# An adaLN block with a Mamba-2 mixer and a LoRA mixture on 8 cores: modulation columns on VectorE, an own order for the last two steps

## Chip, cores and metric

The kernel runs on 8 NeuronCores of one Trainium2 chip. The metric is the device time in microseconds of the slowest core. The cores don't talk to each other: each computes 256 of the 2048 output tokens (a batch row of 512 tokens is shared by two cores).

## The reference

```python
mod = (silu(c) @ wmod).reshape(4, 6, 1, 512)          # sa, ca, ga, sb, cb, gb
ga, gb = sign(g) * max(|g|, 0.25)                      # for both gates
h = layernorm(x) * (1 + ca) + sa
x = x + ga * attn(h)
h = layernorm(x) * (1 + cb) + sb
x = x + gb * ffn(h)

# attn: a Mamba-2 mixer. x is (4, 512, 512), 128 heads of 64, 8 groups, state 128
proj = h @ in_proj_w.T                                 # gate 8192 | x 8192, B 1024, C 1024 | dt 128
xBC = silu(causal_conv4(xBC) + conv_b)
dt = softplus(dt + dt_bias); dA = -exp(A_log) * dt
y = ssd(x, B, C, dA, dt) + D * x                       # intra-chunk part, inter-chunk part
g = y * silu(gate); g = rmsnorm_per_group(g) * norm_w
out = g @ out_w.T

# ffn: base + LoRA of the two best of 8 experts
w = top-2 of softmax(h @ W_router.T), renormalised
out = h @ W_base.T + b_base + 2 * sum_e w_e * (h @ A_e.T) @ B_e.T
```

## The kernel before

Everything is one program with a queue of instructions per engine, written out by hand; semaphores (`wait_ge`, `then_inc`) are the only link between the queues, and each engine works strictly in its own order. That order is what the change edits, for the most part.

**Tiles.** A core holds 256 prefix tokens (two tiles of 128, masked to zero on cores that own the first half of a row) and its own 256 tokens (`MT` = 2 tiles). The projection works on blocks of 128 channels: group g has `NA` = 10 blocks (B, C and eight x blocks), 80 in all. fp32 operands are split into an fp16 high and low part and a product is made of three fp16 matmuls (`three`, L512 to L514). Weights come as 512 KB pieces ("x", "g" for gate, "o" for output) into five `raw` buffers; ScalarE makes the high half (`split_hi`, L795) and VectorE the low half (`split_lo`, L368).

**Stages.** A lead normalises x, computes hT (the modulated LayerNorm output, transposed), the dt chain, and the first 12 blocks. Then come `NT` = 16 steps: step T has group g = T // 2 and own tile m = T % 2. A step projects five blocks ahead (`project`), convolves them (`tap0` on ScalarE, three `tap` on VectorE, `silu` on ScalarE), transposes them back (`x_transposes`, evacuated by `x_evac` or `x_weigh`), makes two gate halves (`gate`, `gate_silu`), the scores and decays of the next tile (`scores`, `decay_arg`, `decay`, `weigh`, `s_head`, `s_rest`), the intra and inter parts of y (`intra`, `inter`, `y_inter`, `y_sum`, `y_all`), and finishes the tile before (`norm`, `g_transposes`, `gT_head`, `gT_rest`, `out_product`). Projections end with step 13, so the steps 14 and 15 have fewer operations. Behind them stands the feed-forward part: two tiles with LayerNorm, transposes, router and LoRA product, base product, top-2 routing on VectorE, and the output.

**Modulation.** `MOD` = (0, 1, 2, 5, 3, 4) is the order of the six 512x512 chunks of wmod, loaded in turn into the space of `wo_hi` and `wo_lo` by `load_wmod(n)`. Chunks 0 and 1 (shift and scale of the first LayerNorm) and 3 and 4 (of the second; n = 4 and 5) are wanted as columns, so `modulation(n)` makes 16 outputs of one column from 32 matmuls with one moving column (L686). Chunks 2 and 5, the gates, are wanted as rows (L682, eight matmuls). silu(c) is made from a tanh and two VectorE operations. `modulation(0)` stands ahead of the LN transposes (L696), `modulation(1)` behind them, (2) and (3) in the middle and at the end of the lead, (4) and (5) in step 0. ScalarE makes all of hT (L981 to L984).

**Banks.** Three PSUM banks go round for projections and gates (`wait_bank`): a block waits until the block or gate three places ahead has been evacuated; gate(T,1) waits for `gate_silu(T,0)`. `obank` holds the output product and, before, the modulation; `sbank`, `ybank`, `xbank`, `gbank` have one user at a time.

**The end.** `out_product(T)` waits for both halves of gT and, in even steps, for all four weight splits. Behind `out_product(15)` TensorE does, for both tiles, transposes, router, base product, and then the LoRA products; ScalarE makes the eight columns of both tiles ahead of the first exp; VectorE does both tiles' norm ahead of the first routing.

## Time and profile before

| | us |
|---|---|
| median of 3 runs (645.94 to 648.01) | 646.71 |
| the profiled execution | 644.69 |
| its span on the slowest core (core 1) | 643.0 |
| spans of the eight cores | 637.0 to 643.0 |

| engine | busy us | share of the span | instructions |
|---|---|---|---|
| TensorE, matmul | 585.8 | 91% | 3332 |
| VectorE | 525.3 | 82% | 789 |
| ScalarE | 503.4 | 78% | 887 |
| GpSimd | 341.4 | 53% | 283 |

The page gives shares over the whole span; a stage has its own limits, which are read from busy time by stage and from the timelines. In a timeline row the figures are the start and the length in us (for merged rows the length of the group), the line, the operation, its operands (output, arrow, inputs, buffer numbers left out), shapes and count, and in brackets the idle time ahead of it on its engine and who ended it. A row's length includes the pipeline, so that neighbours overlap a little; the distance from start to start is what an operation costs in its queue. PEclk is the granted TensorE clock, 1.00 being 2.4 GHz and 0.50 being 1.2 GHz.

### The profile page before, as it was taken

The page shows a single profiled execution, that of the slowest core. Times are in us where ns is not written, and L with a number is a line of the kernel's source. Part 1 is how long each engine was busy: PE and PEld are TensorE (multiplying, and loading weights), DVE is VectorE, ACT ScalarE, POOL GpSimd, SP SyncE. Part 2 cuts the span into 40 slices and gives each one's busy share as a digit, 9 for nine tenths or more (in the row PEclk, how much of TensorE's full clock was granted, in tenths as well). Part 3 has the DMA queues.
Part 4 walks back from the last instruction along what each step waited for, and adds up shares of the span by engine and source line. Part 5 has one row for each costly group of instructions (what it writes and reads, how often), then busy time and mean ns, then how long its engine had stood idle before and what let it go on. Part 6 is the DMA issues. An engine that isn't in the chain of part 4 may idle for free.

```text
span 643.0 us, 9831 instructions; the slowest of 8 cores (637.0 to 643.0 us)
## 1 busy us (share of the span) xinstructions
PE 585.8 (91%) x3332; PEld 310.3 (48%) x3332; DVE 525.3 (82%) x789; ACT 503.4 (78%) x887; POOL 341.4 (53%) x283
## 2 busy tenths in 40 slices
PE   1879989969999999999999999999999999788885
PEld 1824536525554545454555555554555455344332
DVE  4069974698989898989898989898989898867645
ACT  1099887488979897989899898989898979759412
POOL 1000336446485848584858485848583958485210
PEclk9999997879999999999999999999999999889779
DMA  8423586245353536453533545434534443092000
GB/s 243 147 80 130 167 259 200 66 127 157 107 189 92 168 92 180 107 164 98 167 130 132 131 140 156 132 132 130 165 133 132 130 132 95 6 268 76 1 1 33
DMA packets 26211, 83.47 MB, mean 130 GB/s; under 512 B 3121, under 2 KB 3761, under 8 KB 26034
## 3 DMA queue, kind: packets, MB, share of 16 engines
q1 hardware_dynamic: 25314, 82.25, 42.1%
q10 hardware_dynamic: 848, 0.60, 0.4%
q8 instruction: 27, 0.44, 0.3%
q14 instruction: 22, 0.18, 0.1%
HBM read 82.18 MB, written 0.66 MB: 129 GB/s over the span
## 4 chain that ended last, share of the span: by engine, by line
ACT 26%; issue 20%; DVE 19%; PE 17%; POOL 14%; DMA 2%; SPq 0%; ACTq 0%; POOLq 0%; DVEq 0%
ACT dec L887 6%; DVE wo_lo L368 5%; DVE z L1109 5%; PE bank L686 4%; ACT z L811 3%; PE bank L512 3%; PE bank L513 3%; PE bank L514 3%; POOL g_sb L1559 3%; ACT s_hi L904 2%; POOL s_lo L375 2%; ACT wo_hi L795 2%; POOL xdt L1534 2%; ACT L895 2%; DMA wo_hi<-in_wmod 2%
## 5 line engine op out<-in xcount | busy, mean ns | idle before, releaser
L1109 DVE SCALAR_TENSOR_TENSOR z<-bank,conv_c,z 128x511 f32<-128x511 f32 (+3 forms) x240 | 171.2, 716 | 27.4 <-ACT z L811 24.8
L512 PE MATMUL bank<-hT_hi,wx_hi 128*128 128x512 f16 (+1 forms) x320 | 118.1, 369 | 4.0 <-DVE z L1109 2.7
L513 PE MATMUL bank<-hT_lo,wx_hi 128*128 128x512 f16 (+1 forms) x320 | 117.9, 368 | 0.0
L514 PE MATMUL bank<-hT_hi,wx_lo 128*128 128x512 f16 (+1 forms) x320 | 117.9, 368 | 0.0
L375 POOL TENSOR_TENSOR s_lo<-dec,s_hi 128x1024 f16<-128x1024 f32 x28 | 59.9, 2140 | 108.3 <-ACT s_hi L904 108.3
L887 ACT ACTIVATE dec<-dec,cols 128x128 f32<-128x128 f32 x256 | 77.9, 389 | 3.3 <-DMA dec<-cum_dram 3.3
L826 ACT ACTIVATE z<-z 128x512 f32<-128x512 f32 x64 | 40.2, 628 | 44.1 <-DVE z L1109 44.0
L1534 POOL TENSOR_TENSOR xdt<-xall,cols 128x512 f32<-128x512 f32 x32 | 34.3, 1071 | 65.8 <-DVE pw L1412 60.2
L1545 POOL TENSOR_TENSOR xdt_lo<-xdt,xdt_hi 128x512 f16<-128x512 f32 x32 | 46.8, 1461 | 38.4 <-ACT xdt_hi L912 38.4
L811 ACT ACTIVATE z<-bank,conv_c 128x512 f32<-128x512 f32 x80 | 59.5, 747 | 3.1 <-PE bank L514 3.1
L512 PE MATMUL bank<-wo_hi,gT_hi 128*128 128x512 f16 x128 | 51.0, 398 | 5.6 <-DVE wo_lo L368 4.1
L368 DVE SCALAR_TENSOR_TENSOR wx_lo<-raw,wx_hi 128x1024 f16<-128x1024 f32 x40 | 55.1, 1380 | 1.0 <-ACT wx_hi L795 1.0
L1182 DVE TENSOR_TENSOR dec<-dec,sc 128x1024 f32<-128x1024 f32 x32 | 49.2, 1538 | 4.6 <-ACT dec L895 4.6
L368 DVE SCALAR_TENSOR_TENSOR wo_lo<-raw,nw,wo_hi 128x512 f16<-128x512 f32 x64 | 52.5, 870 | 0.0
L512 PEld LDWEIGHTS bank<-hT_hi,wx_hi 128*128 128x128 f16 x320 | 31.4, 98 | 42.0 <-DVE z L1109 10.1
L513 PE MATMUL bank<-wo_lo,gT_hi 128*128 128x512 f16 x128 | 51.2, 400 | 0.0
L512 PE MATMUL bank<-wg_hi,hT_hi 128*128 128x512 f16 x128 | 51.0, 398 | 0.0
L513 PE MATMUL bank<-wg_lo,hT_hi 128*128 128x512 f16 x128 | 50.8, 397 | 0.0
L514 PE MATMUL bank<-wo_hi,gT_lo 128*128 128x512 f16 x128 | 50.8, 397 | 0.0
L514 PE MATMUL bank<-wg_hi,hT_lo 128*128 128x512 f16 x128 | 50.5, 395 | 0.0
L540 PE MATMUL bank<-ident,z 128*128 128x128 f32 x256 | 39.3, 277 | 11.1 <-DVE xall L1129 9.8
L382 POOL TENSOR_TENSOR g_sb<-g_sb,sg 128x512 f32<-128x512 f32 x28 | 38.3, 1368 | 19.2 <-DVE g_sb L1165 19.2
(193 smaller groups left out, 1357.9 us busy)
## 6 DMA issues: line engine op xcount, KB each, us to landing
raw<-in_w SPq DMA_DIRECT2D x104, 512.0 KB, 5.9
dec<-cum_dram SPq DMA_DIRECT2D x32, 512.0 KB, 6.2
wo_hi<-in_wmod SPq DMA_DIRECT2D x6, 512.0 KB, 8.7
wo_lo<-in_wmod SPq DMA_DIRECT2D x6, 512.0 KB, 10.0
xall<-in_x SPq DMA_DIRECT2D x4, 256.0 KB, 4.4
wg_hi<-in_wb SPq DMA_DIRECT2D x1, 1024.0 KB, 12.6
z<-gate_dram SPq DMA_DIRECT2D x2, 256.0 KB, 14.1
z<-in_x SPq DMA_DIRECT2D x2, 256.0 KB, 13.9
```

The source lines that it names most:

```text
L368: ins = V.scalar_tensor_tensor(lo, r, scale, hi, op0=ALU.mult, op1=ALU.subtract)
L375: e.tensor_tensor(s_lo[:, h, :], dec_buf(T, h), s_hi[:, h, :], ALU.subtract).then_inc(slo_done, 1)
L512: mm(out_ap, ah, bh, start=(k == 0), stop=False)
L513: mm(out_ap, ah, bl, start=False, stop=False)
L514: last = mm(out_ap, al, bh, start=False, stop=(k == n_k - 1))
L811: A(z[:, n % NZ, 0:w], proj[pos % NPB][:, 0:w], ACT.Identity, bias=conv_b(g, j), scale=conv_w(g, j, 3)).then_inc(tap0_done, 1)
L826: A(dst, z[:, n % NZ, lo:w], ACT.Silu).then_inc(xc_done, 1)
L887: r = A(dk, dk, ACT.Relu, bias=minus_cum[:, k:k + 1])
L1109: V.scalar_tensor_tensor(z[:, n % NZ, s:w], proj[pos % NPB][:, 0:w - s], conv_w(g, j, 3 - s), z[:, n % NZ, s:w], op0=ALU.mult, op1=ALU.add ...
L1182: V.tensor_tensor(dv, dv, sc[:, T % 2, :].unsqueeze(1).to_broadcast([P, HH, P]), ALU.mult).then_inc(s_done, 1)
L1534: G.tensor_tensor(hview(xdt[:, h, :], HP), half(main_x(g, m), h), heads(col(T, 1, h), HP), ALU.mult).then_inc(xdt_done, 1)
L1545: G.tensor_tensor(xdt_lo[:, h, :], xdt[:, h, :], xdt_hi[:, h, :], ALU.subtract).then_inc(xlo_done, 1)
```

## The change

- The six chunks of wmod are laid out on the host as they lie in SBUF; chunks 0, 1, 3 and 4 are transposed. A row of c is loaded a second time, broadcast to all partitions (`silu_row`), by ScalarE's queue. ScalarE's Silu replaces the tanh form.
- `mod_columns(n)` on VectorE makes the columns of chunks 0, 1, 3, 4: one product with an accumulated output for each of the four columns. TensorE keeps only the two rows, `modulation(2)` ahead of project(0) and `modulation(3)` behind project(1). Columns of n = 4 and 5 are made in the middle of the lead.
- `h_full` and the high half are separate operations; ScalarE makes h_full for k = 0 and 2, VectorE for 1 and 3.
- Loads, lead orders and step orders of all engines are rewritten. In a step: inter ahead of the x transposes; scores ahead of intra; tap0(s) ahead of x_evac; s_head(T,1) behind decay_arg and x_head; gate_silu(T,0) behind silu(s), norm and heads_of(1); on VectorE prefix_state, tile_state and y_all one or two places later; on GpSimd x_rest(T,1) behind x_dt(T+1,0) and gated(T,0) behind scale_state(T,1).
- `out_product` is divided into `out_half(T, h)`, each piece waiting for its own weight split.
- The last two steps and the feed-forward part have an own order on every engine (`tail`). The first tile's transposes and router stand between the two halves of the last output product, its routing ahead of the second tile's norm; a table load for exp is put ahead (`exp_table`).

```diff
             def load_wmod(n):
-                wait_pos(sp, modps_done, n - 1)
+                if n in (2, 3):
+                    sp.wait_ge(modc_done, n - 1)
+                if n in (4, 5):
+                    sp.wait_ge(modps_done, n - 3)
@@ sync, lead
                 load_piece(PRO_PIECES[1])
+                load_wmod(2)
                 load_piece(PRO_PIECES[2])
                 load_piece(PRO_PIECES[3])
+                load_wmod(3)
+                load_wmod(4)
                 load_piece(PRO_PIECES[4])
+                load_wmod(5)
@@ sync, the last two steps
+            def tail():
+                load_dec(NT - 1, 0)
+                load_dec(NT - 1, 1)
+                end_loads(NT - 2)
+                last_pieces(NT - 2)
@@ tensor, step
                 project(s)
+                inter(T, 0)
                 x_transposes(s - LAG)
-                inter(T, 0)
                 gate(T, 0)
-                if T == 0:
-                    modulation(4)
...
                 project(s + 1)
+                scores(T + 1)
                 intra(T, 0)
-                scores(T + 1)
@@ tensor, lead
+                for k in range(KT):
+                    ln_transposes(k)
+                dt_product()
+                modulation(2)
                 project(0)
                 project(1)
+                modulation(3)
                 project(2)
@@ tensor, end of tail()
+                g_transposes(NT - 1, 0)
+                g_transposes(NT - 1, 1)
+                out_half(NT - 1, 0)
+                ffn_transposes(0)
+                ffn_router(0)
+                out_half(NT - 1, 1)
+                ffn_base(0)
+                ffn_transposes(1)
+                ffn_turn(0)
+                ffn_router(1)
+                ffn_base(1)
+                ffn_lora(0)
+                ffn_turn(1)
+                ffn_lora(1)
@@ scalar, step
                 silu(s - 1)
+                tap0(s)
                 x_evac(s - LAG)
                 squares(T - 1, 1)
-                tap0(s)
                 heads_of(0)
-                s_head(T, 1)
-                x_evac(s + 1 - LAG)
                 decay_arg(T + 1, 0)
                 x_head(T, 1)
+                s_head(T, 1)
                 tap0(s + 1)
+                silu(s)
+                norm(T - 1)
+                x_evac(s + 1 - LAG)
+                heads_of(1)
                 gate_silu(T, 0)
-                norm(T - 1)
-                silu(s)
-                heads_of(1)
                 tap0(s + 2)
@@ scalar, tail(), first part
+                decay_arg(NT - 1, 0)
+                squares(NT - 3, 1)
+                s_head(NT - 2, 1)
+                norm(NT - 3)
+                gate_silu(NT - 2, 0)
...
+                squares(NT - 2, 1)
+                decay(NT - 1, 1)
+                split_hi(LAST_O[0])
+                x_head(NT - 1, 1)
+                norm(NT - 2)
@@ vector
+            def mod_columns(n):
+                w = wmod_sb[n % 2]
+                for c in range(KT):
+                    if c % 2 == 0:
+                        dve.wait_ge(wmod_ld[n % 2][c // 2], 16 * (n // 2 + 1))
+                    k = MOD[n] * KT + c
+                    r = V.scalar_tensor_tensor(w[:, c, :], w[:, c, :], 1.0, silu_row, op0=ALU.mult, op1=ALU.mult, accum_out=mod_sb[:, k:k + 1])
+                r.then_inc(modc_done, 1)
@@ vector, lead
+                x_norm()
+                dtw_low()
+                mod_columns(0)
+                mod_columns(1)
+                mod_scale()
+                h_full(1)
+                conv_scale()
+                h_low(0)
+                h_full(3)
...
                 tap(0, 1)
-                split_lo(dve, V, PRO_PIECES[2])
+                dt_log1p(2)
                 tap(0, 2)
                 tap(0, 3)
-                dt_log1p(2)
...
                 split_lo(dve, V, PRO_PIECES[3])
+                mod_columns(4)
                 tap(3, 3)
                 tap(4, 1)
+                norm_scale()
                 tap(4, 2)
                 tap(4, 3)
                 tap(5, 1)
+                mod_columns(5)
@@ gpsimd, step
                 scale_state(T, 0)
-                gated(T, 0)
                 y_sum(T, 1)
                 scale_state(T, 1)
+                gated(T, 0)
                 gated(T, 1)
```

## Rows read from the trace of the kernel before

**Rows 1.** Busy time by stage: each engine's us and count, clock, DMA share, GB/s
```profile
core 1: us, PE busy (x) PEld busy (x) DVE busy (x) ACT busy (x) POOL busy (x), PEclk, DMA share, GB/s
40.90:90.50 49.60, 46.70 (x224) 22.19 (x224) 44.69 (x65) 44.32 (x68) 8.73 (x7) 1.00 0.60 183
91.00:129.40 38.40, 36.00 (x210) 21.68 (x209) 23.05 (x33) 24.95 (x44) 19.64 (x15) 0.87 0.43 136
129.40:138.20 8.80, 3.17 (x16) 1.49 (x17) 8.73 (x17) 6.91 (x13) 0.75 (x1) 0.82 0.04 9
376.80:408.60 31.80, 31.32 (x190) 16.22 (x188) 30.03 (x43) 28.05 (x48) 21.95 (x17) 1.00 0.49 130
408.60:442.60 34.00, 33.18 (x199) 17.36 (x200) 30.51 (x46) 30.85 (x58) 21.47 (x19) 1.00 0.43 147
561.60:609.50 47.90, 40.35 (x231) 19.76 (x230) 32.62 (x42) 30.36 (x55) 26.58 (x26) 0.86 0.39 116
609.50:622.10 12.60, 9.52 (x35) 4.02 (x34) 4.16 (x8) 1.19 (x2) 0.55 (x1) 0.73 0.01 1
622.10:643.00 20.90, 13.77 (x47) 6.72 (x45) 13.00 (x38) 5.33 (x15) 3.05 (x3) 0.93 0.07 25
```

**Rows 2.** Timeline of TensorE in the lead
```profile
13.37 6.95 PE L686 MATMUL bank<-silu_c,wo_hi 128*128 128x1 f32 x32 [13.37 <-DMA wo_hi<-in_wmod]
...
23.63 6.83 PE L686 MATMUL bank<-silu_c,wo_lo 128*128 128x1 f32 x32
...
40.92 0.39 PE L512 MATMUL bank<-hT_hi,wx_hi 128*128 128x512 f16 x1 [1.21 <-DVE wx_lo L368]
...
57.04 3.59 PE L682 MATMUL bank<-wo_hi,silu_c 128*1 128x512 f32 x8
```

**Rows 3.** Timeline of VectorE in the lead
```profile
14.17 0.69 DVE L1349 SCALAR_TENSOR_TENSOR s_lo<-sg,s_hi 128x512 f16<-128x512 f32 x1
30.49 0.17 DVE L1352 COPY mod_sb<-bank 128x8 f32<-128x8 f32 x1 [15.63 <-PE bank L686]
...
30.90 0.23 DVE L1357 TENSOR_SCALAR mod_pre<-mod_sb,small 128x8 f32<-128x8 f32 x1
...
42.94 0.69 DVE L1373 SCALAR_TENSOR_TENSOR xall<-xall 128x512 f32<-128x512 f32 x1
```

**Rows 4.** Timeline of ScalarE, step 0 and a steady step
```profile
103.66 2.44 ACT L887 ACTIVATE dec<-dec,cols 128x128 f32<-128x128 f32 x8 [3.33 <-DMA dec<-cum_dram]
...
403.98 0.19 ACT L868 ACTIVATION_READ_ACCUMULATOR junk<-g_sb 128x1 f32 x1
```

**Rows 5.** Timeline of TensorE in step 0
```profile
95.60 5.26 PE L686 MATMUL bank<-silu_c,wo_hi 128*128 128x1 f32 x32 [0.87 <-ACT acc L916]
...
111.36 3.87 PE L686 MATMUL bank<-silu_c,wo_lo 128*128 128x1 f32 x32
...
138.23 1.08 PE L540 MATMUL bank<-ident,z 128*128 128x128 f32 x4 [5.66 <-DVE xall L1129]
```

**Rows 6.** Busy time by stage, two us behind the first product of step 0
```profile
100.00:102.00 2.00, 2.00 (x7) 1.48 (x7) 0.00 (x0) 0.32 (x1) 2.00 (x3) 0.50 0.73 145
```

**Rows 7.** Timelines of ScalarE and TensorE in a steady odd step
```profile
410.42 0.58 ACT L859 ACTIVATE sg<-bank 128x512 f32<-128x512 f32 x1
410.90 1.15 ACT L874 ACTIVATE g_sb<-g_sb,rstd 128x1024 f32<-128x1024 f32 x1
411.94 0.63 ACT L826 ACTIVATE z<-z 128x512 f32<-128x512 f32 x1
412.46 1.33 ACT L795 ACTIVATE wo_hi<-raw,nw 128x512 f16<-128x512 f32 x2
...
413.12 0.38 PE L512 MATMUL bank<-wg_hi,hT_hi 128*128 128x512 f16 x1
```

**Rows 8.** Timelines of TensorE, ScalarE and VectorE at the end
```profile
593.23 1.12 PE L560 MATMUL bank<-ident,g_sb 128*128 128x128 f32 x4 [2.83 <-ACT g_sb L874]
...
630.09 1.28 ACT L1089 ACT_TABLE_LOAD   x1
...
631.79 0.16 DVE L1501 RECIPROCAL rt<-rt 128x1 f32<-128x1 f32 x1 [3.07 <-ACT rt L1089]
```

More of the change, by code:

```diff
@@ L490, in step @@
                 piece(T, 6)
-                end_loads(T)
             lead()
-            for T in range(NT):
+            def tail():
[3 more added lines that the diff above has]
+                last_pieces(NT - 2)
+            for T in range(NT - MT):
                 step(T)
+            tail()
             for i in range(MT):
@@ L1067, in lead, with exp_table, ffn_columns @@
                 s_head(0, 0)
-                copy_row(5)
-            act.wait_ge(conv_ready, 1)
-            act.wait_ge(hlo_done, KT)
-            act.wait_ge(dtw_step, 2)
-            lead()
-            for T in range(NT):
-                step(T)
-            squares(NT - 1, 1)
-            norm(NT - 1)
-            for h in range(2):
-                gT_head(NT - 1, h)
-            for i in range(MT):
+            act.dma_start(silu_row, cr_in.partition_broadcast(P)).then_inc(cr_ld, 16)
+            act.dma_start(c_sb[:], c_in).then_inc(c_ld, 16)
+            act.dma_start(small[:, 0:3], small_in).then_inc(small_ld, 16)
+            act.dma_start(wdt_raw, wdt_in).then_inc(wdt_ld, 16)
+            act.dma_start(conv_c[:], conv_in).then_inc(conv_ld, 16)
+            lead()
+            def exp_table():
+                A(mod_pre[:, 0:1], neghalf[:, 0:1], ACT.Exp)
+            def ffn_columns(i):
                 act.wait_ge(fT_done, i + 1)
```

535 lines of the change are left out of this document (345 added, 190 removed).

## The prediction

> **What bounds the kernel now.** I read the page first (TensorE busy for 91% of the span), then busy time by stage, then the timelines of the stages that look loose. The average hides four different stretches, and the table by stage separates them [rows 1]. (a) In the lead (40.9 to 90.5 us) three engines are close together: TensorE 46.70, VectorE 44.69, ScalarE 44.32 of 49.6 us. (b) In step 0 (91.0 to 129.4) only TensorE is full, 36.00 of 38.4; VectorE has 23.05 and ScalarE 24.95, and the granted clock is 0.87. (c) In a steady pair of steps (376.8 to 442.6) TensorE is busy for 64.50 of 65.8 us at clock 1.00: this bounds some 400 us of the span, and an order can win back no more there than the idle 1.3 us of each pair. (d) In the last two steps and the feed-forward end nothing is full: 40.35 of 47.9 us at clock 0.86, then 9.52 of 12.6 at 0.73, then 13.77 of 20.9. The change edits all four, so I make a sum by stage.
>
> **The change part by part. Before the first projection.** The products L686 for chunks 0 and 1 go: 32 matmuls with one moving column each, 6.95 and 6.83 us, on the path before and behind the LN transposes [rows 2]. VectorE idled 15.63 us behind them, from the end of `dtw_low` at 14.86, and `mod_pre` was there at 31.13 [rows 3]. In their place stand eight `scalar_tensor_tensor` of 128x512 with an accumulated output, each over two SBUF operands. The trace has the operation without the accumulation: 0.69 us [rows 3]. Rows overlap their successors (ScalarE's at 411.94 lasts 0.63, the next begins after 0.52 [rows 7]), so 0.58 is the lower end; the upper is 0.69 and the 0.19 us of ScalarE's accumulator read [rows 4], 0.88. I take 0.70, near the row of the same operation: 2.8 us a chunk, ends 2.3 and 3.5. x lands later because 256 KB for the broadcast row of c are loaded beside it: at 147 GB/s for a DMA share of 0.43 [rows 1], so 342 GB/s in full, that is 0.8 us. Then `dtw_low` ends at 15.7, the eight columns at 21.3, and `mod_scale` (two small operations) at 21.8: 9.3 us earlier. Dividing `h_full` over ScalarE and VectorE takes 2 us off the twelve activations of some 0.52 that made hT. But modulation(2), eight fp32 matmuls in 3.59 us [rows 2], now stands ahead of project(0). dt's three-product then runs from some 24 to 29.3, modulation(2) to 33, and project(0) starts at 33 where it started at 40.92 [rows 2]: **8 us earlier**. If x or the chunks land later still, each us is lost one for one.
> The Trainium skill bears on the disputed duration. Its page "Vector Engine (DVE) Microarchitecture Reference", section "Points that are easy to get wrong", says that this kind of instruction halves its throughput with two non-bf16 SBUF sources. The plain form runs over two fp32 SBUF operands in 0.69 us for 512 elements [rows 3], as fast as the trace lets any pass of 512 elements be, so the row doesn't agree for the form without accumulation; no run yet shows it with one.
>
> **The rest of the lead.** VectorE's own work now limits it. It enters 8 us early. Chunks 4 and 5 add 2 x 2.8 us of columns, `norm_scale` 0.2, and one weight split (1.2) has been done before entry. `dt_log1p(2)` is moved ahead of tap(0,2): it waits for tap0(0), copy_row(2), two table loads of 1.28 us [rows 8] and two activations on ScalarE, about 3 us with taps queued behind it, and project(3) behind the taps for its bank. Of the 4.9 us that VectorE idled in this stretch [rows 1] I give back half. That makes -8 + 5.8 - 1.2 + 3.0 - 2.5, so the lead ends **2.9 us earlier**: most of the early gain is spent again. On TensorE the two row products (3.6 us each) only change place. SP's queue gets chunks 2 to 5 ahead of later weight pieces, 1.5 us for each 512 KB at the rate above; the pieces behind are wanted later than that, so nothing. It also frees the load of dec(1,0), for which ScalarE waited 3.33 us behind chunks 4 and 5 [rows 4].
>
> **Step 0.** The products for chunks 4 and 5 (5.26 and 3.87 us) leave TensorE [rows 5]. Behind the first of them the granted clock is 0.50, that is 1.2 GHz [rows 6]; the mean of 0.87 over 38.4 us is 10 us at half clock, 5 us of work lost, and I give 3 of these to what stands behind the two products. So TensorE loses some 12 us of its 36.0. The stage is then set by ScalarE (24.95) and VectorE (23.05) [rows 1], with handovers. I take 25 + 4 = 29.2 us in place of 38.4: **9.2 us**. The ends are 25 (all handovers gone, 13.4) and 33 (5.4). The stall after it, 5.66 us in front of the transposes at 138.23 [rows 5], stays: VectorE is busy for 8.73 of 8.8 us there [rows 1] with late_modulation, of which one small copy goes.
>
> **The steady steps.** inter(T,0) ahead of the x transposes and scores ahead of intra give back small waits of TensorE on VectorE; the ceiling is 1.3 us a pair. Against that, gate_silu(T,0) is moved behind silu(s), norm and heads_of(1). In an odd step it ended at 411.0 and TensorE started gate(T,1), which needs its bank, at 413.12: 2.1 us of slack. The three ahead of it take 0.52, 1.04 and 1.23, that is 2.8 from start to start [rows 7]. So it is 0.7 us too late, and about 0.1 in even steps. Gain and loss cancel: **0**, with -7 (all idle gone) and +5 (0.8 a pair) as ends. POOL's gated(T,0) goes behind two other operations of about 1 us each and has longer than that until its squares: nothing.
>
> **The last two steps and the end.** From 561.6 to 609.5 TensorE idles 7.5 us [rows 1], 2.83 of it in front of the g transposes at 593.23 for ScalarE's norm [rows 8], and after such waits works at half clock (the mean of 0.86 is 13 us at 0.5), for which I estimate 3 us of lost work. norm now stands ahead of gate_silu, its table load and decay_arg, each quarter of the output product waits for its own weight split only, and squares come ahead of decay. Of these 10.5 us I take **6** (ends 2 and 10). Between 609.5 and 622.1 out_half(15,0) starts before the second gT_lo, but ffn_transposes(0), its four columns on ScalarE and router(0), about 3 us, stand in front of out_half(15,1): zero. After 622.1 the first tile's routing (VectorE at 631.79 behind a 3.07 us wait for the exp, itself behind a table load and the second tile's columns [rows 8]) has moved under out_half(15,1), and the table is loaded before. Left behind the last product are mixed(1), statistics and norm 4.7; transposes, columns, router 2.5; route(1) 3.7; turn, copy and LoRA product 1.7; ffn_out(1) 1.4; output DMA and close 2.7. That is 16.7, read off the same operations of the last 20.9 us [rows 1]: **4.2**. SP issues the four last output weight pieces behind end_loads, some 10 us of transfer, and they are wanted more than 15 us later: nothing.
> Sum: 2.9 + 9.2 + 0 + 6 + 4.2 = **22.3 us**. The profiled execution took 644.69 (span 643.0 and 1.7 around it), so 622.4; it lies 2.0 below the median of the runs, so I forecast 624.5.
>
> **Rivals.** (1) *The middle keeps its handovers.* The columns come at the slow end, the lead is even, step 0 goes to 33 us, and the tail gives a third: 0 + 5.4 + 0 + 2 + 4.2 = 11.6, some 635. For it: three engines within 2.4 us of each other in the lead. Against: VectorE's 15 idle us in step 0. (2) *The accumulating form takes a second pass*, 0.70 + 0.53 = 1.2 us each: 16 x 0.5 = 8 us back, 632.5. The page's rule named above would do this. (3) *Everything loose closes*: 2.9 + 13.4 + 7 + 10 + 4.2 = 37.5, some 609; it needs orders that fit in all stages. (4) *Slower than before.* gate_silu(T,0) behind norm holds TensorE up by the full 2.8 us in each of the 13 steps with projections, since ScalarE waits there for rstd or for the taps of silu(s) first, in the stretch that bounds 400 us: 36 us against 22.3 gained, some 660. It decides from 1.7 us per step; the slack of 2.1 us speaks against it. (5) *The early gain isn't there*, since the start is bound by data that lands: TensorE's first product waited 13.37 us for its DMA [rows 2]. Against it: VectorE idled 15.63 us behind TensorE alone. 22.3 less 8, so 632.5.
>
> **Chances.** Forecast 0.50, (1) 0.20, (2) 0.06, (3) 0.13, (4) 0.04, (5) 0.04, and 0.03 for no effect within 0.3% (2 us, about what a measurement of this kernel can tell from none). From 612 to 638 it takes in (1), (2), (5) and part of (3). Faster 0.92, same 0.03, slower 0.05.
>
> **What would show it.** Right: mod_pre near 21.8 us; project(0) near 33; VectorE nearly without idle from there to 80; no granted clock of 0.50 around 100 us; pairs of 65.8 us still; 16.7 us from the last product to the end. The columns' duration, 0.70 or 1.2 us, is read directly. Wrong: TensorE idle behind ScalarE's gate row in each step, or a pair longer than 67 us; the stall at 138 gone (then more is won); the last output product held up by router(0).

## The result, and the profile after

The changed kernel takes 621.23 us (median of 4 runs, 620.49 to 621.61 and one disturbed run of 642.95), the kernel before 646.91 beside it: a ratio of 0.9597, 95% interval 0.9579 to 0.9616, so 26 us or 4% faster. The forecast was 624.5. The profiled execution took 620.49 us with a span of 618.8 (core 5), where before it was 644.69 and 643.0 (core 1).

Busy time by stage of the changed kernel, the counterpart of [rows 1]: the start of the products, the lead, step 0, the stretch behind it, step 1, a steady pair, the last steps, the last output product, and what is left behind it.
```profile
core 5: us, PE busy (x) PEld busy (x) DVE busy (x) ACT busy (x) POOL busy (x), PEclk, DMA share, GB/s
24.70:35.20 10.50, 7.91 (x20) 1.90 (x20) 6.99 (x11) 9.47 (x14) 0.00 (x0) 1.00 0.84 277
35.20:86.00 50.80, 39.88 (x199) 19.81 (x199) 44.74 (x77) 41.06 (x65) 6.21 (x6) 0.96 0.60 170
86.00:119.00 33.00, 31.46 (x164) 15.44 (x164) 26.10 (x35) 26.72 (x46) 24.40 (x17) 0.91 0.39 114
119.00:129.00 10.00, 4.07 (x18) 1.96 (x19) 9.93 (x19) 7.46 (x14) 0.77 (x1) 1.00 0.03 7
129.00:162.00 33.00, 32.13 (x194) 17.38 (x195) 30.27 (x47) 28.81 (x54) 18.72 (x17) 0.95 0.61 190
382.93:414.07 31.14, 30.54 (x196) 16.93 (x194) 28.88 (x45) 29.27 (x52) 19.01 (x16) 1.00 0.47 147
414.07:448.17 34.10, 33.24 (x196) 17.26 (x194) 32.06 (x44) 29.72 (x54) 24.43 (x19) 1.00 0.39 130
546.60:588.20 41.60, 36.03 (x232) 18.50 (x229) 34.81 (x43) 34.35 (x64) 27.16 (x27) 0.96 0.52 134
588.20:602.10 13.90, 10.05 (x45) 5.57 (x45) 7.14 (x23) 3.91 (x9) 2.97 (x3) 0.88 0.00 1
602.10:618.80 16.70, 11.40 (x35) 5.25 (x34) 8.54 (x24) 2.26 (x8) 1.81 (x2) 0.97 0.08 31
```
The steady pair takes 65.24 us with TensorE busy for 63.78, where it took 65.8 with 64.50 before. Everything else moved more: the last steps' 47.9 us have become 41.6 at clock 0.96 (0.86 before), the end 20.9 has become 16.7, and the lead has grown from 44.7 us between project(0) and scores(0) to 50.8, with TensorE busy for only 39.88 of them.

VectorE at the start of the changed kernel, the counterpart of [rows 3]:
```profile
9.31 0.69 DVE L1457 BATCH_NORM_STATS2 bn<-xall 128x6 f32<-128x512 f32 x1 [8.11 <-DMA xall<-in_x]
...
17.63 0.68 DVE L1473 SCALAR_TENSOR_TENSOR s_lo<-sg,s_hi 128x512 f16<-128x512 f32 x1
18.23 0.68 DVE L1334 SCALAR_TENSOR_TENSOR wo_hi<-wo_hi,yin 128x512 f32<-128x512 f32 x1
18.84 0.08 DVE L1334 DVE_READ_ACCUMULATOR wo_hi<-wo_hi,yin 128x1 f32 x1
18.84 0.68 DVE L1334 SCALAR_TENSOR_TENSOR wo_hi<-wo_hi,yin 128x512 f32<-128x512 f32 x1
...
24.46 0.23 DVE L1481 TENSOR_SCALAR mod_pre<-mod_sb,small 128x8 f32<-128x8 f32 x1
```
A column costs 0.61 us from start to start (18.23 to 18.84), and the read of the accumulator is hidden behind the next one. But the statistics of x begin at 9.31 us, where they began at 4.48 before. Those of the last tile, which `dtw_low` and the columns wait for, begin at 13.54 in place of 10.08, so 3.5 us later, and one chunk of wmod lands 0.92 us after VectorE wants it. So `mod_pre` starts at 24.46 and is there at 24.69, not at 21.8.

TensorE in the timeline of the changed kernel, the counterpart of [rows 2, 5, 7]: its first matmul of project(0), and three of its waits, in the lead, in step 1 and in a steady step:
```profile
35.20 0.39 PE L522 MATMUL bank<-hT_hi,wx_hi 128*128 128x512 f16 x1
...
58.37 0.61 PE L522 MATMUL bank<-hT_hi,wx_hi 128*128 128x512 f16 x1 [3.29 <-DVE z L1234]
...
129.00 0.63 PE L550 MATMUL bank<-ident,z 128*128 128x128 f32 x4 [4.74 <-DVE xall L1254]
...
403.74 0.39 PE L522 MATMUL bank<-wg_hi,hT_hi 128*128 128x512 f16 x1 [0.60 <-ACT sg L924]
```
The next table divides the span of the slowest core by milestones of TensorE: starts of project(0), of scores(0), of the output products for tiles 0, 11 and 14, and of the last matmul of tile 15's product. All its numbers are differences of such starts in the timelines; "changed" is the profiled execution above, "again" the same kernel on the chip of the last experiments.

| stretch, us | before | changed | again | before, mean of 8 cores | changed, mean of 8 cores | forecast, change |
|---|---|---|---|---|---|---|
| start to project(0) | 40.92 | 35.20 | 33.54 | 39.93 | 33.26 | -8 |
| project(0) to scores(0) | 44.70 | 50.82 | 50.78 | 44.67 | 50.79 | +5.1 |
| scores(0) to product 0 | 76.56 | 67.09 | 65.81 | 76.92 | 65.96 | -9.2 |
| product 0 to product 11 | 361.45 | 360.29 | 359.88 | 361.46 | 359.82 | 0 |
| product 11 to product 14 | 79.07 | 68.41 | 69.47 | 78.16 | 67.96 | -6 |
| product 14 to last matmul | 19.05 | 20.12 | 20.95 | 18.06 | 19.31 | 0 |
| behind it | 21.25 | 16.87 | 16.77 | 21.25 | 17.61 | -4.2 |

On the slowest cores the largest part is the one that the forecast had as third: 10.7 us between the products 11 and 14. The slowest core is another one in each execution, and a stretch of it can lie far from the same stretch on the other seven. On the mean of the eight cores step 0 gives 11.0 us and the last steps 10.2. Where the slowest core misleads below, the mean stands beside it.

### The profile page after: what moved, and what is told of

The parts are those of the page before. It is cut to its first block, busy times and chain, and to the rows that moved or that the text cites. A ratio compares the mean times of both kernels' runs of the same rounds, so it can differ in the third digit from the quotient of the medians.

```text
span 618.8 us, 9603 instructions; the slowest of 8 cores (611.8 to 618.8 us)
## 1 busy us (share of the span) xinstructions
PE 551.6 (89%) x3204; PEld 289.7 (47%) x3204; DVE 539.2 (87%) x821; ACT 505.3 (82%) x887; POOL 346.0 (56%) x283
## 4 chain that ended last, share of the span: by engine, by line
ACT 31%; DVE 24%; PE 20%; issue 15%; POOL 4%; DMA 3%; SPq 1%; ACTq 0%; DVEq 0%; POOLq 0%
ACT dec L952 9%; DVE z L1234 6%; DVE wo_lo L371 6%; PE bank L522 4%; PE bank L524 4%; PE bank L523 4%; ACT z L876 4%; ACT L960 3%; ACT wo_hi L858 2%; ACT z L891 2%; DMA wo_lo<-in_wmod 2%; ACT dec L960 2%; PE bank L618 2%; ACT wg_hi L858 2%; DVE yin L1272 2%
## 5 line engine op out<-in xcount | busy, mean ns | idle before, releaser
L1743 POOL TENSOR_TENSOR xdt_lo<-xdt,xdt_hi 128x512 f16<-128x512 f32 x32 | 41.0, 1281 | 34.0 <-ACT xdt_hi L977 34.0
L1757 POOL TENSOR_TENSOR g_sb<-xall,dcol 128x512 f32<-128x512 f32 x32 | 54.4, 1700 | 0.0
L385 POOL TENSOR_TENSOR g_sb<-g_sb,sg 128x512 f32<-128x512 f32 x28 | 42.1, 1504 | 20.6 <-DVE g_sb L1292 20.6
L522 PE MATMUL bank<-wg_hi,hT_hi 128*128 128x512 f16 x128 | 49.2, 384 | 3.1 <-ACT sg L924 3.0
L586 PE MATMUL bank<-wo_hi,gT_hi 128*128 128x512 f16 x128 | 49.5, 387 | 0.2 <-DVE gT_lo L1263 0.2
L587 PE MATMUL bank<-wo_lo,gT_hi 128*128 128x512 f16 x128 | 49.3, 385 | 0.0
L523 PE MATMUL bank<-wg_lo,hT_hi 128*128 128x512 f16 x128 | 49.3, 385 | 0.0
L524 PE MATMUL bank<-wg_hi,hT_lo 128*128 128x512 f16 x128 | 49.2, 384 | 0.0
L588 PE MATMUL bank<-wo_hi,gT_lo 128*128 128x512 f16 x128 | 49.0, 383 | 0.0
L524 PEld LDWEIGHTS bank<-hT_hi,wx_lo 128*128 128x128 f16 x320 | 31.5, 99 | 35.2 <-issue 1.4
```

What stands on the lines that cost most here:

```text
L522: mm(out_ap, ah, bh, start=(k == 0), stop=False)
L523: mm(out_ap, ah, bl, start=False, stop=False)
L524: last = mm(out_ap, al, bh, start=False, stop=(k == n_k - 1))
L586: mm(obank[:, :], gT_hi[:, k, :], wo_hi[:, k, :], start=(k == 0), stop=False)
L587: mm(obank[:, :], gT_hi[:, k, :], wo_lo[:, k, :], start=False, stop=False)
L588: r = mm(obank[:, :], gT_lo[:, k, :], wo_hi[:, k, :], start=False, stop=(k == XB - 1))
```

## The experiments

Ratios are to the kernel before in the same rounds. The changed kernel stood at 0.9597 and, once more beside the last experiments, at 0.9582: differences under 0.25% are decided by the traces or not at all.

**The row of c.** Theory A: the broadcast load of the row holds the tiles of x up. Two kernels, one that issues it last, one that has a copy of the row for each partition.
```diff
-            act.dma_start(silu_row, cr_in.partition_broadcast(P)).then_inc(cr_ld, 16)
             act.dma_start(c_sb[:], c_in).then_inc(c_ld, 16)
...
             act.dma_start(conv_c[:], conv_in).then_inc(conv_ld, 16)
+            act.dma_start(silu_row, cr_in.partition_broadcast(P)).then_inc(cr_ld, 16)
```


> The broadcast load of the row of c is issued last on ScalarE's queue, behind the four small loads, where the changed kernel issues it first. Theory A (the row's 256 KB hold the tiles of x up, and VectorE limits the lead): the first statistics of x, which began at 9.31 us in the changed kernel and at 4.48 before, begin at 4.5 to 6 again, mod_pre is there near 21.5 us (24.69), project(0) starts near 32 (35.20), and the kernel ends 2.5 to 3.5 us earlier, some 618. Rival B (the lead is held by something that doesn't start with x, a weight piece or TensorE's own work): project(0) starts 3 us earlier, scores(0) doesn't, and the time stays within 1 us of the changed kernel. Rival C (x is late for another reason, since before's order of loads on the other queue changed too): the first statistics stay near 9.3 us and nothing moves.

Measured: 617.89 us, 0.9586 (0.9563 to 0.961). The statistics begin at 3.64 to 4.72 us on the eight cores (5.70 to 9.31 in the changed kernel), so the broadcast was what held x. But the row itself now comes last: ScalarE waits for it 6.70 us, until 17.59, and VectorE's first column waits 2.97 us for ScalarE. `mod_pre` is there at 19.4 to 23.7 us on the eight cores, hardly better than 20.6 to 24.7, and project(0) starts at 34.35. The wait has only changed its name; neither A's 3 us nor C.
```diff
-            act.dma_start(silu_row, cr_in.partition_broadcast(P)).then_inc(cr_ld, 16)
+            act.dma_start(silu_row, cr_in).then_inc(cr_ld, 16)
...
-                         c=c[b].reshape(KT, P).T, cr=c[b]))
+                         c=c[b].reshape(KT, P).T, cr=np.tile(c[b], (P, 1))))
```


> The row of c is written out 128 times in memory and loaded from there, each partition from its own row, in the same place of ScalarE's queue: the same 256 KB, no broadcast from one row. In the changed kernel the 16 DMA engines moved 44 to 50 GB/s while the broadcast was under way and the first statistics began at 5.7 to 9.3 us on the eight cores (4.5 to 5.2 before). Theory A (128 reads of one row of memory are slow by themselves and hold up what is queued beside them): with rows of their own the first statistics begin at 4.5 to 5.8 us on all cores, mod_pre is there by 21 on the slowest core (24.46), the spread between cores shrinks, and the time falls by 2 to 3 us against the changed kernel. Rival B (it is the amount: 256 KB more ahead of x, as my prediction had it, at 342 GB/s): the start is 0.8 us later than before in both kernels, so the numbers of the changed kernel come again, 7 to 9 us, and the time is the same.

Measured: 617.18 us, 0.9561 (0.9539 to 0.9583). The statistics begin at 4.36 to 6.40 us and `mod_pre` is there at 19.4 to 22.3: against the changed kernel 1.2 us less at the early end and 2.4 at the late one. Both late ends lie some tenths to 1.3 us above what was expected. The DMA engines' busy share and their GB/s, in slices of 0.75 us from the start, with the landing times, for the changed kernel:
```profile
DMA  0008989909968999999999899998996899899999
GB/s 0 0 0 85 153 46 44 49 5 191 74 44 178 344 267 344 404 398 411 355 175 202 290 410 371 250 208 271 356 388 232 175 224 213 240 350 399 317 295 295
...
xall<-in_x SPq DMA_DIRECT2D x4, 256.0 KB, 10.0
yin<-in_cr ACTq DMA_DIRECT2D x1, 256.0 KB, 9.3
```
and with a row for each partition:
```profile
DMA  0045999967789989999989987699479999999999
GB/s 0 0 22 120 188 371 250 143 192 184 230 312 333 376 284 311 317 331 284 279 270 278 353 235 236 253 254 158 82 164 229 169 197 371 393 382 300 371 399 426
...
xall<-in_x SPq DMA_DIRECT2D x4, 256.0 KB, 7.1
yin<-in_cr ACTq DMA_DIRECT2D x1, 256.0 KB, 5.0
```
The same 256 KB: from one row they take 9.3 us to land and the engines, busy for 0.8 to 0.9, move 44 to 49 GB/s in three slices; from 128 rows they take 5.0 us, and the rate never falls so low while the engines are as busy. So theory A holds for the load. Its 2 to 3 us in the time are not shown: project(0) starts at 32.04 us on the mean of the eight cores, against 33.26 and 32.67 in the changed kernel, and the ratios 0.9561 against 0.9582 and 0.9597 have overlapping intervals.

**What limits the lead.**
```diff
+                if n >= 4:
+                    for h in range(2):
+                        dve.wait_ge(wmod_ld[n % 2][h], 16 * (n // 2 + 1))
+                    k = MOD[n] * KT
+                    V.memset(mod_sb[:, k:k + KT], 0.5).then_inc(modc_done, 1)
+                    return
```


> The eight column instructions of chunks 4 and 5 are replaced by one small fill each: this part of the computation (shift and scale of the feed-forward) is left out, its loads and waits are kept. It prices VectorE's share of the lead. Theory A (VectorE, without idle from 43.9 to 88.7 us, sets the lead's end): scores(0), at 86.02 us in the changed kernel, comes by 8 x 0.61 = 4.9 us earlier, less at most 1 us, and the kernel ends some 4 us earlier, near 617. Rival B (TensorE and ScalarE are as tight, with 39.88 and 41.06 busy of 50.8 us): scores(0) comes 0 to 1.5 us earlier and the time stays within 1.5 us.

Measured: 616.71 us, 0.9562 (0.954 to 0.9584). Project(0) to scores(0) takes 48.02 us in place of 50.8: of 4.9 us taken off VectorE 2.8 come through, between A and B.
```diff
-                dt_log1p(2)
                 tap(0, 2)
                 tap(0, 3)
+                dt_log1p(2)
```


> dt_log1p(2) is put back behind tap(0,3) on VectorE, its place in the kernel before. In the changed kernel VectorE waits for it 3.68 us at 43.31. Theory A (VectorE limits the lead): the wait falls by the two taps now ahead of it, 1.2 us, the lead ends 1 to 1.5 us earlier and the time falls by as much. My prediction charged this move with 3.0 us, so by it the time would fall by up to 3. Rival B (the chain of dt is the longer one: its scan, its transposes, the columns of the decay): the wait is only moved onto lay_columns or the decay, scores(0) stays or comes later, and the time stays within 0.7 us or grows.

Measured: 618.51 us, 0.9597 (0.9572 to 0.9622), no change. VectorE's wait falls from 3.68 to 2.10 us, but a later one for ScalarE's tap0 grows from 0.40 to 1.55, and project(0) to scores(0) takes 50.74 us. That is rival B: the order here is free, and my 3.0 us for it were no cost of the move. VectorE's work counts (above), this wait doesn't.

**The gate row in the steady steps.**
```diff
                 tap0(s + 1)
+                gate_silu(T, 0)
                 silu(s)
                 norm(T - 1)
                 x_evac(s + 1 - LAG)
                 heads_of(1)
-                gate_silu(T, 0)
```


> In the steps 0 to 13 gate_silu(T,0) stands directly behind tap0(s+1) again, ahead of silu(s), norm, the evacuation and the second weight split. Theory A (the row is late for the bank of gate(T,1), as the prediction said, 0.7 us in odd steps): TensorE's waits for it, 3.0 us in five pairs of the changed kernel, go; a pair takes 64.6 us in place of 65.23 and the time falls by some 4 us. Rival B (what is pushed back behind it, silu(s) and norm(T-1), is then late for the x transposes and the g transposes): the waits turn up there, a pair takes 65.2 or more and the time stays or grows by up to 3 us.

Measured: 618.86 us, 0.9592 (0.957 to 0.9614). The five waits of TensorE for the gate row, 2.8 us in all between 187 and 513 us, are gone, yet its waits there sum to 5.99 us where the same kernel without the edit has 6.86, since those for `yin` grow from 2.06 to 3.13 and 0.87 for `gT_lo` come in. Product 0 to 11 takes 360.16 us, not less. Rival B: one wait stood in for another.

**Step 0.** The kernel before, with the two products cut:
```diff
-                        for k in range(KT):
+                        for k in range(1 if n >= 4 else KT):
```


> The kernel before, with the products of chunks 4 and 5 in step 0 cut from 16 matmuls of one moving column to 4 each: three quarters of that sum is left out, loads and waits are kept. It prices TensorE's part of the gain in step 0 by itself. Theory A (step 0 is bound by TensorE, 5.26 and 3.87 us for the products and half clock behind them): some 6.8 us of matmuls go and part of the loss at half clock, and step 0 shortens by 6 to 8.5 us; the time falls from 645 to about 638. Rival B (the engines wait for handovers there, or for the chunks' DMA, and the order of the change did the work): it falls by 3 us or less.

Measured: 640.0 us, 0.9911 (0.9887 to 0.9935), so 5.7 us less, just under A's range. The stretch from scores(0) to product 0 lies between A and B. On the slowest core it takes 73.69 us in place of 76.56, but the other seven have 71.45 to 72.52; on the mean of the eight it is 72.22 in place of 76.92. So of 7.1 us of matmuls (5.26 and 3.87 in [rows 5], 1.05 and 0.95 left) 4.7 show there. ScalarE still waits 4.68 us for the decay load at 105.26 in it, and TensorE 3.73 and 5.66 us for the copies of x. In the changed kernel the decay wait is gone from this stretch. So the products alone are less than half of the 11.0 us that the stretch lost on the mean of the cores; what the earlier loads and what the new order give was not separated.

**The last two steps.** The old order of the steps 14 and 15 on all five engines, the new end:
```diff
             def tail():
-                gate(NT - 2, 0)
-                inter(NT - 2, 0)
...
+                step_before(NT - 2)
+                step_before(NT - 1)
```


> The changed kernel with steps 14 and 15 in the order of the kernel before on all five engines (loads too), while the router of the first tile stays ahead of the second half of the last output product. It isolates the own order of the last two steps, for which the prediction had 6 us between the end of step 13 and the first half of the last product. Theory A (the gain is the order): the stretch from out_half(13) to out_half(15,0), 68.4 us in the changed kernel (513.4 to 581.81 for the starts of the products 11 and 14) and 79.1 before (523.63 to 602.7), goes back up by 8 to 10 us; the time rises to some 628 against 619. Rival B (most of the gain is the wait of each quarter of the product for its own weight split, which stays here): it rises by 1 to 3 us only.

Measured: 624.01 us, 0.967 (0.9646 to 0.9694), 4.8 to 5.7 us slower than the changed kernel. Product 11 to 14 takes 74.34 us on the slowest core (68.4 and 69.5 with the own order, 79.07 before), but 69.83 to 72.81 on the other seven. On the mean of the eight it is 71.58, against 67.96 and 68.48 with the own order and 78.16 before. So the order is worth 3.1 to 3.6 us there and another 1.2 to 1.4 behind product 14, between A and B; 6.6 of the 10.2 us are there without it. The kernel before with quarters looks for them:
```diff
-                    for q in range(XB // 2):
-                        wait_split(pe, ("o", T // MT, q))
...
+                for k in range(XB):
+                    if T % MT == 0 and k % 2 == 0:
+                        wait_split(pe, ("o", T // MT, k // 2))
...
```


> The kernel before, with each quarter of the output product waiting for its own weight split only, in place of all four ahead of the product. My prediction counted it in the last two steps alone. Theory A (it is worth most in step 13, where two projections are missing and the fourth split is late): the stretch between the starts of the output products 11 and 12, 31.08 us before and 28.08 in the changed kernel and in the one with the old tail, falls to some 28, the one from 13 to 14 falls from 22.97 to about 20.7 as in the kernel with the old tail, and the time falls by some 5 us, to 640. Rival B (the waits are only moved, the product starts early and stands in front of its third quarter; it was the order of the other queues): less than 1.5 us.

Measured: 641.59 us, 0.9945 (0.9925 to 0.9965), 3.5 us. Product 11 to 14 takes 74.96 us, 4.1 less than before (on the mean of the eight cores 73.49, 4.7 less): 11 to 12 falls from 31.08 to 29.67, 12 to 13 from 25.02 to 23.85, 13 to 14 from 22.97 to 21.44. TensorE's waits at the products 12 and 14, before and with quarters:
```profile
554.71 0.42 PE L512 MATMUL bank<-wo_hi,gT_hi 128*128 128x512 f16 x1 [1.95 <-DVE wo_lo L368]
...
602.70 0.59 PE L512 MATMUL bank<-wo_hi,gT_hi 128*128 128x512 f16 x1 [2.13 <-DVE wo_lo L368]
```
```profile
554.66 0.39 PE L574 MATMUL bank<-wo_hi,gT_hi 128*128 128x512 f16 x1 [0.54 <-DVE gT_lo L1141]
...
599.95 0.39 PE L574 MATMUL bank<-wo_hi,gT_hi 128*128 128x512 f16 x1 [0.72 <-DVE gT_lo L1141]
```
The waits of 1.95 and 2.13 us for the fourth split become 0.54 and 0.72 for `gT_lo`. That is theory A, with a somewhat smaller size. On the mean of the cores 4.7 of the quarters and 3.1 to 3.6 of the order make 7.8 to 8.3 of the 10.2 us; the other 2 are in no experiment.

**The router ahead of the last half product.** Not shown in the cut are two calls that move with it, `ffn_turn(0)` on TensorE and `ffn_exp(0)` on ScalarE.
```diff
                 out_half(NT - 1, 0)
+                out_half(NT - 1, 1)
                 ffn_transposes(0)
                 ffn_router(0)
-                out_half(NT - 1, 1)
...
-                route(0)
                 mixed(1)
                 ffn_stats(1)
                 ffn_norm(1)
+                route(0)
                 route(1)
```


> The changed kernel with the feed-forward end in the old order: both halves of the last output product first, then transposes, columns and router of the first tile, then of the second; VectorE routes both tiles at the end; ScalarE computes both tiles' columns ahead of the first exp. The table load stays early. Theory A (the prediction's 4.2 us behind the last product, at no cost ahead of it): the end behind the last product grows from 16.7 to some 20 us, and the product itself comes 1 to 1.5 us earlier, since the router no longer stands in front of its second half (588.2 to 602.1 in the changed kernel is 13.9 us, 12.6 before): 2.5 to 3 us slower. Rival B (the last product is bound by gT_lo, so the router ahead of it costs nothing, and the table load was half of the gain): 1.5 us slower or less.

Measured: 619.81 us, 0.9584 (0.9558 to 0.961), not slower at all. The end behind the last product did grow, to 19.80 us from 16.8, but product 14 to the last matmul takes 17.30 us where the changed kernel takes 20.1 to 21.0. In the changed kernel:
```profile
595.51 0.66 PE L761 MATMUL bank<-ident,xall 128*128 128x128 f32 x4 [1.04 <-DVE xall L1385]
...
596.81 1.88 PE L772 MATMUL bank<-wg_lo,xall 128*128 128x136 f32 x8 [0.64 <-ACT xall L1163]
598.48 0.63 PE L586 MATMUL bank<-wo_hi,gT_hi 128*128 128x512 f16 x1
```
and with the router behind:
```profile
595.92 0.38 PE L586 MATMUL bank<-wo_hi,gT_hi 128*128 128x512 f16 x1
```
The first half ends near 594.4, and the second starts at 598.48, partly at half clock (0.63 us a matmul, 0.38 at the full one). On these cores the router's place trades 3 us for 3 us. On the mean of the eight it gives 2.2 to 2.6 us behind the last product (19.85 with the router behind, 17.61 and 17.28 in the changed kernel) and costs 3.9 to 4.1 in front (15.44 against 19.31 and 19.59). Of theory A the size of the end was right; the price in front was expected at 1 to 1.5 us and is 3 to 4. Rival B's number came, but not its reason, since the router ahead isn't free.

**The gate rows of late_modulation.** From 119 to 129 us VectorE is busy for 9.93 of 10 us and TensorE waits 2.72 and 4.74 us for it. The first try gives the eight operations on rows of one partition to GpSimd, as ten, in the lead, where it is idle:
```diff
-                for v, sign in rows:
-                    V.tensor_scalar(sign, v, 0.0, 2.0, ALU.is_ge, ALU.mult).then_inc(gate_step, 1)
...
+            gate_signs()
             pool.wait_ge(cols_done, 3)
```


> The changed kernel with the eight operations on the two gate rows (4.1 us of VectorE between 121.76 and 125.8 us) done by GpSimd in the lead, as ten, while it waits for the decay columns. In the changed kernel VectorE is busy 9.93 of 10 us from 119 to 129 and TensorE waits 2.72 and 4.74 us for its copies and products of x. Theory A (these waits, my prediction's stall that stays, come of the gate rows): the second wait falls by some 4 us, the later milestones come 3 to 4 us earlier and the time falls to 0.9535 to 0.955 of the kernel before. Rival B (VectorE is full in step 1 anyway and TensorE's product order keeps the stall): the later milestones move by less than 1 us.

Measured: 620.96 us, 0.9613 (0.9589 to 0.9637), not faster but slower than the changed kernel. At its own place theory A holds: the stall falls from 4.74 to 1.14 us (the distance between the two transposes from 8.81 to 5.21), and scores(0) to product 0 takes 62.39 us (65.81). But project(0) to scores(0) takes 55.83 us (50.78). GpSimd and VectorE in the lead of this kernel:
```profile
50.52 2.94 POOL L1829 TENSOR_TENSOR acc<-acc,g_sb 1x512 f32<-1x512 f32 x2
53.54 2.93 POOL L1832 TENSOR_SCALAR acc<-acc 1x512 f32<-1x512 f32 x2
56.55 3.45 POOL L1835 TENSOR_TENSOR acc<-acc,g_sb 1x512 f32<-1x512 f32 x2
```
```profile
48.13 0.68 DVE L1506 SCALAR_TENSOR_TENSOR xall<-xall 128x512 f32<-128x512 f32 x1
...
50.64 0.73 DVE L1234 SCALAR_TENSOR_TENSOR z<-bank,conv_c,z 128x511 f32<-128x511 f32 x1
51.29 3.13 DVE L1515 TENSOR_TENSOR_SCAN xall<-dec,xall 128x256 f32<-128x256 f32 x3
...
56.01 1.21 DVE L371 SCALAR_TENSOR_TENSOR wx_lo<-raw,wx_hi 128x1024 f16<-128x1024 f32 x1
57.14 1.75 DVE L1334 SCALAR_TENSOR_TENSOR wo_hi<-wo_hi,yin 128x512 f32<-128x512 f32 x1
```
and VectorE in the second execution of the changed kernel, the scan and the column:
```profile
49.85 1.31 DVE L1528 TENSOR_TENSOR_SCAN xall<-dec,xall 128x256 f32<-128x256 f32 x3
...
53.45 0.68 DVE L1334 SCALAR_TENSOR_TENSOR wo_hi<-wo_hi,yin 128x512 f32<-128x512 f32 x1
```
Beside GpSimd's one-partition operations the scan takes 3.13 us in place of 1.31 and a column 1.75 in place of 0.68, while the tap, one of whose tensors is in PSUM, stays at 0.73. Not every operation with two inputs in SBUF is slowed: those at 48.13 and 56.01 take what they take elsewhere, 0.68 and 1.21 us.

The second try keeps the rows on VectorE and puts them where it shows idle time, and loads the row of c as above:
```diff
                 tap(11, 3)
+                gate_rows_part(0)
                 prefix_state(0, 0)
...
+                if T == 0:
+                    gate_rows_part(1)
                 y_inter(T, 0)
...
+                    gate_rows_part(2)
+                    V.tensor_scalar(mchunk(4), mchunk(4), 1.0, None, ALU.add)
+                    gate_rows_part(3)
                 mask_scores(T + 1)
```


> The changed kernel with two edits: each partition loads its own copy of the row of c, as in the kernel with that edit alone (0.9561), and VectorE's eight operations on the gate rows (4.1 us, at 121.76 to 125.8 in the changed kernel, where VectorE is busy 9.93 of 10 us) stand in three places where the trace shows VectorE idle: 1.57 us before the copy of the first state, 1.21 before y_inter(0,0), 2.12 before mask_scores(1), in all 4.9 us. GpSimd does nothing of them. Theory A (the stall of 4.74 us in step 1 comes of the gate rows, as it fell to 1.14 with them on GpSimd, and that kernel lost in the lead what it won here): scores(0) stays near 84.5 us, the stall falls below 1.5 us, the stretch from scores(0) to out(0), 65.8 us in the changed kernel, falls to 62 to 63, and the time falls by 3 us beyond the load's gain, to 0.951 to 0.953 of the kernel before. Rival B (the gaps are handovers on a chain that passes through VectorE, so work put there delays it): the stretch stays at 64 us or more and the time at 0.955 or more.

Measured: 620.44 us, 0.9604 (0.9586 to 0.9621). The start gained (project(0) at 31.32, on the mean of the cores 31.57 against 33.26 and 32.67) and the stall fell to 1.52 us, but scores(0) to product 0 takes 69.30 us (mean 68.29 against 66.0). The end of this core, 19.08 us against 16.8 to 17.4 on the other seven, adds 2 us that are no part of step 0: its second base product takes 5.17 us in place of 3.60, most of it at half clock. VectorE and GpSimd in step 0:
```profile
89.47 4.06 DVE L1349 SCALAR_TENSOR_TENSOR acc<-state,acc 1x512 f32<-1x512 f32 x2
...
97.89 3.50 DVE L1347 TENSOR_SCALAR acc<-acc 1x512 f32<-1x512 f32 x2
```
```profile
89.32 2.22 POOL L378 TENSOR_TENSOR s_lo<-dec,s_hi 128x1024 f16<-128x1024 f32 x1 [4.25 <-ACT s_hi L969]
91.51 1.49 POOL L1760 TENSOR_TENSOR g_sb<-xall,dcol 128x512 f32<-128x512 f32 x1
```
The pair that took 1.28 us at 122.54 in the changed kernel, where GpSimd had 0.77 us of work in 10, takes 4.06 beside GpSimd, and the one that took 0.75 takes 3.50. Neither of my theories had this: the gaps of 1.2 to 2.1 us were large enough for the durations that I had read, and those durations belonged to a stretch without GpSimd. Rival B's number came. These two pairs alone take 5.5 us more than was read for them, which is enough for the loss; that B's handovers have no part in it isn't shown.

**The changed kernel again.**

> The changed kernel once more, beside the kernels of this call on the same chip. All theories expect 0.9597 of the kernel before, within 0.25%, and the same milestones; it shows how far the slowest core's start and its span vary: by the theory that the broadcast of the row of c makes x land late and unevenly, the first statistics come at 6 to 9 us on the eight cores again.

Measured: 618.6 us, 0.9582 (0.9559 to 0.9604). The statistics begin at 5.34 to 8.10 us, a little below the range given, and the slowest core has 617.2 us. No kernel tried beats the changed one beyond its interval; the row of its own for each partition (0.9561) comes nearest.

## Why the prediction came out near, point by point

The time was forecast at 624.5 in 612 to 638 and measured at 621.23. Most terms of the sum were off, and it is near by luck in part: the lead and the last output product gave 3.3 and 1.1 us less than forecast, the last two steps and the steady steps 4.7 and 1.2 more.

- **Before the first projection, forecast -8, measured -5.7 (-6.7 on the mean of the cores).** The columns were even cheaper than 0.70 us. The step that failed is the arrival of x: I costed the row's 256 KB at a mean rate of 342 GB/s, 0.8 us, and the last tile of x was 3.5 us later on this core, the first 4.8. The pair of loads shows why: the broadcast from one row is slow by itself and holds up the others. `mod_pre` near 21.8 us was right for the middle of the eight cores (20.62 to 24.69), wrong for the slowest one. Core 7, with 20.62, has a span of 611.8, core 5, with 24.69, has 618.8; on the cores between, the order isn't strict.
- **The lead, forecast -2.9 at its end, measured +0.4 (-1.3 in the second execution).** "Most of the early gain is spent again" was right, and more of it. Between project(0) and scores(0) VectorE is busy for 44.8 us, 3.7 more than before, where the forecast had 4.6 more. The failed term is the idle time: with 3.0 us for `dt_log1p(2)` and 2.5 given back it had half a us more, and VectorE is idle for 6.1 us in place of 3.7, of which 3.68 at 43.31 are its wait for ScalarE in the chain of dt. Taking back the move that I had named as its cause changes nothing, and with the late columns left out the stretch still takes 48.02 us against 44.70. What holds those 3.3 us stays open.
- **Step 0, forecast -9.2, measured -9.5 (-11.0 on the mean of the cores).** The size is right, its reason only in part. With the products cut, the stretch falls by 4.7 us on the mean of the cores, and the whole time by 5.7. That ScalarE and VectorE would then set the stage failed: TensorE is busy for 31.46 of 33.0 us from scores(0) on, they for 26.72 and 26.10. Nor is the half clock gone; it stands earlier, behind TensorE's waits of 3.10 and 2.25 us ahead of scores(0), with a granted clock of 0.50 from 86.02 to 92.10. "The stall after it [...] stays" was right: 2.72 and 4.74 us stand where 1.53 and 5.66 stood.
- **Steady steps, forecast 0, measured -1.2.** A pair is 0.5 us shorter, which makes 2.4 us in this stretch, and 1.2 of them are lost again in step 1. The 0.7 us in odd steps for the gate row were read as 0.6 us, five times, and as the experiment on it shows, they cost nothing of their own.
- **The last two steps, forecast -6, measured -10.7 between the products 11 and 14 (-10.2 on the mean of the cores).** Some 6 are in the stretch that I had costed, from 561.6 us on, the rest ahead of it, in the end of step 13, for which I had no term. The failed step is that I counted the wait for all four weight splits only in the last two steps; the product of tile 12 waited 1.95 us for it too. On the mean of the cores the waits alone give 4.7 us and the order 3.1 to 3.6.
- **The last output product, forecast 0, measured +1.1 to +1.9 (+1.3 and +1.5 on the mean of the cores).** That the 3 us of the router stand in front "of out_half(15,1): zero" failed. With the router behind, the stretch takes 17.30 us in place of 19.05, and the wait of 1.41 us for the second gT_lo, ahead of the product at 613.89 in the kernel before, is gone. But the router in front takes 2.8 to 3.7 (3.9 to 4.1 on the mean): its transposes wait 1.04 us for the norm, its products 0.64 for the columns, and the half product behind starts at half clock.
- **Behind it, forecast -4.2, measured -4.4 (-3.6 on the mean of the cores).** Right in size, and the undone kernel shows that 3.0 of it (2.2 to 2.6 on the mean) is the router's place. The other 1.4 us are in that kernel too, which kept the early table load among other things; they were not divided.

Of the rivals, the second pass of the accumulating form is out: a column's row lasts 0.68 us and the next begins after 0.61, where the row without the accumulation lasts 0.69 [rows 3]. The Trainium skill's "Vector Engine (DVE) Microarchitecture Reference", section "Points that are easy to get wrong", has half throughput for this form with two such sources. As a second pass, which is how the rival priced it, the measurement decides against it. But 0.69 us is not as fast as any pass of 512 elements goes in the trace, as the prediction has it: four `tensor_scalar` of 128x512 take 1.92 us at 12.34 in the kernel before, 0.46 from start to start, and the columns are a third slower than that.

The early gain that "isn't there" (rival 5) came true by less than a third. Gate rows that hold TensorE up in each step (rival 4) were there with 0.6 us in the odd steps and were absorbed; the rival's 36 us counted 13 steps with projections, and the steps 0 to 13 are 14.

## What to carry to other kernels

A duration read from a trace holds for its neighbourhood: before moving an operation whose operands all lie in SBUF, look at what GpSimd does at the new place, not only at whether the engine is idle. A broadcast load costs more than its bytes, so price it by the landing times around it. A stretch read on the slowest core alone can be off by 2 to 3 us, so compare its mean over all cores before dividing a gain among causes. And when one wait has been taken away without effect, compare the sum of waits in the stretch, since another has usually taken its place.

## What the hardware showed that was not expected

- **VectorE is slowed by GpSimd in many operations whose operands lie in SBUF.** Columns 0.68 to 1.75 us, scans 1.31 to 3.13, one-partition pairs 1.28 to 4.06 and 0.75 to 3.50, taps with a PSUM operand unchanged. The Trainium skill, "SBUF — State Buffer", section "SBUF: two separate sides", states that an instruction of VectorE with two SBUF inputs contends with one of GpSimd that reads SBUF, and one in a 2-port perf mode with any of GpSimd, for a pair of ports that the one that starts first holds for its whole instruction. The slowed rows with two inputs agree, down to operations on one partition. The pair that went from 0.75 to 3.50 has one input, and no row shows its mode. Rows at 45.99, 48.13 and 56.01 us with two inputs were not slowed; around the first and the last of them GpSimd's pairs took 3.93 and 3.45 us in place of 2.94, so that GpSimd seems to have lost the time there.
- **128 reads of one row of 2 KB** take 9.3 us to land where 128 rows of their own take 5.0, and the tiles of x beside them 10.0 in place of 7.1.
- **GpSimd's operations on a single partition** took 1.47 us each for 512 elements (2.94 for two). Two of its operations on 128 partitions of 512 take as much at 76.47 in the same kernel (2.95 for two), and one at 79.37 takes 1.04: 127 partitions less bought nothing.
- **Half clock comes behind some waits of TensorE.** Behind that of 3.29 us at 58.37 a matmul takes 0.61 us and not 0.38, and the second half of the last product began so at 598.48. Behind the 4.74 us at 129.00 the granted clock is 0.50 from 131 to 133; behind the 0.60 us at 403.74 a matmul takes 0.39.
